# V rounded straight out of PSUM, and b_v carried through W_o into b_o, in a cross-attention + FFN kernel

## The chip, the cores and the metric

One core of one Trainium2 chip runs the whole program. The metric is device microseconds of that core for one execution. Engines are named as in the profile: PE is TensorE (matmuls; PEld its weight loads), DVE is VectorE, ACT is ScalarE, POOL is GpSimd, SP is SyncE, which issues most DMAs. Each engine runs its own instructions strictly in program order and waits on semaphores for the others.

## The reference

Sixteen batches of 128 tokens with 256 features go through one layer. Cut to what matters:

```python
x = x + out_proj(softmax(Q K^T / 4) V)      # Q from layernorm(x), K and V from ctx; 16 heads of 16
#   Q = ln(x) @ w_q.T + b_q;  K = ctx @ w_k.T + b_k;  V = ctx @ w_v.T + b_v
#   out_proj(a) = a @ w_o.T + b_o
h = square(relu(ln(x) @ W_fc.T));  y = h @ W_proj.T
x = x + (number of spikes in 5 steps of mem = 0.9*mem + y - (mem > 1)) / 5
```

The spikes are thresholds on y, so the products before them must be nearly exact in float32. The kernel therefore writes each operand as a sum of low-precision parts (for V three bf16 parts, for Q and K three as well, for the activations and weights a high and a low part) and multiplies the parts. Each row of softmax sums to one, so a constant added to V comes out of the attention unchanged: attention(V + b_v) = attention(V) + b_v.

## The kernel before, in words

**Tiling.** The 16 batches form eight groups g = 0 to 7 of two batches (GB = 2, 256 tokens). Per group there are: a transpose of the normalised x on PE (`p_t`), projections Q and K (`p_mm`; Q of the first three groups uses `p_y`) and V (`p_mm`), an attention over four quarters of four heads for each of the two batches, the output projection, and the FFN in four slices of 256 hidden features.

**Order.** All engines walk the same list of time slots, `for u in QUARTERS`, one slot for each quarter of a batch, so eight slots to a group. Tables of numbers (`T_V`, `T_XB` and so on, lines 91 to 105) say in which slot a step of group g stands: V's projection of group g stands at u = T_V + 8g = -10 + 8g. Within one slot each engine's steps stand in the order of its code. The order is thus written by hand and a step late on one engine holds up whatever stands behind it there. Below, "slot 7" means u modulo 8 = 7, and so on.

**V before.** PE projects ctx into `p_mm` in slot 6 (line 860). In slot 7 DVE adds the bias, `v_rest = p_mm + bias_v` (line 677), and with that has freed `p_mm`; ACT then rounds `v_rest` to bf16 into V's first part (line 503). POOL subtracts that part from `v_rest` in slot 0 (line 411), ACT rounds the rest into V's second part in slot 1 (line 513), and POOL subtracts again, into the third part, in slot 2 (line 416).

**What stands around it.** In slot 6 PE transposes the next group's normalised x into `p_t` (line 764) and ACT copies it out rounded, `xt_hi` (line 553), then normalises two batches (line 462 twice). In slot 7 ACT does the exponential of a quarter (line 475), a square of the FFN (line 482, from group 4 on) and only then V's first part. In slot 7 DVE takes a row maximum (line 663), `v_rest`, and then `xt_lo`, the low part of the transposed x (line 703), which is the last reader of `p_t`. PE's transposes of the attention output in slot 7 (line 869) write `p_t` and so wait for `xt_lo` (`free(t_reader)`, line 867). Behind them on PE, in its own order, stands everything else.

**b_o.** POOL adds `b_o` to X once for each group in slot 7 (line 425, T_XB = -1).

**Warm-up.** PE runs matmuls of no use on an identity matrix (lines 770 and 774) in the early slots, where it has little other work.

Of the kernel before, what the change touches and what calls it, by code (L numbers as in the profile page):

```python
# [40 lines left out]
def xattn_ffn_program(nc, x, ctx_t, wq_t, wk_t, wv_t, wo_t, wfc_t, wproj_t, qk_bias, b_v, b_o, out):  # L41
# [54 lines left out]
    T_V, T_XB = -10, -1  # L96
# [36 lines left out]
    with ctx:  # L133
# [51 lines left out]
        bias_v = sb("bias_v", [P, D], F32)  # L185
# [22 lines left out]
        p_t_bf = p_t[:, :].bitcast(BF16)  # L208

# [19 lines left out]
        bias_qk_in, bias_v_in, bias_o_in = sem("bias_qk_in"), sem("bias_v_in"), sem("bias_o_in")  # L229
        w_hi_done = {n: sem(f"w_hi_{n}") for n, _, _ in w_sizes[0:5]}  # L230
# [12 lines left out]
        v_done, v_a, v_r, v_r2, v_b, v_c = (sem(n) for n in ("v_done", "v_a", "v_r", "v_r2", "v_b", "v_c"))  # L243
# [21 lines left out]
        def _(sp):  # L265
# [21 lines left out]
            sp.dma_start(bias_v[:, :], b_v.partition_broadcast(P)).then_inc(bias_v_in, 16)  # L287
# [3 lines left out]
            for u in QUARTERS:  # L291
                for kind in range(KINDS):

                    g = group_at(u, T_QK[kind] + 2)
                    if g is not None:
                        if g == QKB - 1:

                            for n, _, _ in w_sizes[0:4]:
                                sp.wait_ge(w_hi_done[n], 1)
                                sp.wait_ge(w_lo_done[n], 1)  # L300
                        if g >= QKB:

                            sp.wait_ge(st_done, GQ * (g - QKB + 1))
                        for part, ready in enumerate((qk_a[kind], qk_b[kind], qk_c[kind])):

                            sp.wait_ge(ready, C * (g + 1) if part == 0 else g + 1)
                            for r, p in enumerate(PART_ROWS[kind]):
                                if p == part:

                                    dst = (Q, K)[kind][r:ROWS:BLOCKS, g % QKB, :, :]  # L310
                                    sp.dma_start(dst.rearrange("d (h m) t -> d h (m t)", m=C),
                                                 parts[:, kind, part, :, :].rearrange("p m t -> p (m t)"))\
                                        .then_inc(stacked[kind], 16)
                g = group_at(u, T_CTX + 2)
                if g is not None and g + 1 < G:
                    load_ctx(g + 1)
                if u == T_QK[0] + 2:

                    load_w("o", wo_t)
                    load_w("fc", wfc_t)  # L320
                    load_w("proj", wproj_t)
                g = group_at(u, T_FIN)
                if g is not None:
                    sp.wait_ge(fin_done, g + 1)
                    sp.dma_start(out[GB * g:GB * (g + 1), :, :].rearrange("b s d -> s b d"),
                                 X[:, GB * g:GB * (g + 1), :]).then_inc(out_done, 16)
# [3 lines left out]
        def _(pool):  # L330
# [47 lines left out]
            for u in QUARTERS:  # L378
# [27 lines left out]
                g = group_at(u, T_V + 2)  # L406
                if g is not None:

                    pool.wait_ge(v_a, g + 1)
                    rest = v_rest[:, :, :].rearrange("p k (h d) -> p k h d", h=H)  # L410
                    nc.gpsimd.tensor_tensor(rest, rest, V[:, g % VB, :, :, 0:DH], ALU.subtract).then_inc(v_r2, 1)
                g = group_at(u, T_V + 4)
# [6 lines left out]
                if g is not None:  # L419
                    if g == 0:  # L420
                        pool.wait_ge(bias_o_in, 16)

                    pool.wait_ge(xn_done, GB * (g + 1))
                    xs = X[:, GB * g:GB * (g + 1), :]
                    nc.gpsimd.tensor_tensor(xs, xs, bias_o[:, :].unsqueeze(1).to_broadcast([P, GB, D]),
                                            ALU.add).then_inc(xb_done, 1)
# [25 lines left out]
        def _(act):  # L452
# [15 lines left out]
            for u in QUARTERS:  # L468
# [27 lines left out]
                rest = v_rest[:, :, :].rearrange("p k (h d) -> p k h d", h=H)  # L496
                g = group_at(u, T_V + 1)
                if g is not None:
                    act.wait_ge(v_r, g + 1)
# [3 lines left out]
                    copy(V[:, g % VB, :, :, 0:DH], rest).then_inc(v_a, 1)  # L503
# [6 lines left out]
                g = group_at(u, T_V + 3)  # L510
                if g is not None:
                    act.wait_ge(v_r2, g + 1)
                    copy(V[:, g % VB, :, :, DH:2 * DH], rest).then_inc(v_b, 1)
# [75 lines left out]
        def _(dve):  # L589
# [51 lines left out]
            for u in QUARTERS:  # L641
# [29 lines left out]
                if g is not None:  # L671
                    if g == 0:
                        dve.wait_ge(bias_v_in, 16)
                    dve.wait_ge(v_done, g + 1)
                    if g:
                        dve.wait_ge(v_c, g)
                    nc.vector.tensor_tensor(v_rest[:, :, :], p_mm[:, :].rearrange("p (k d) -> p k d", k=GB),
                                            bias_v[:, :].unsqueeze(1).to_broadcast([P, GB, D]),
                                            ALU.add).then_inc(v_r, 1)
# [57 lines left out]
                if u == T_QK[0] + 1:  # L737
                    split_lo("v", 0)
                if u == T_WO + 1:
                    split_lo("o", 0)  # L740
# [4 lines left out]
        def _(pe):  # L745
# [30 lines left out]
            for u in QUARTERS:  # L776
# [88 lines left out]
                if n is not None:  # L865
# [5 lines left out]
                    t_reader = (ot_lo, n + 1)  # L871
                n = batch_at(u, T_OP)
# [117 lines left out]
```

## Time and profile before

| what | value |
|---|---|
| median of the runs | 274.62 us (274.38 to 274.86, 2 runs) |
| the profiled execution | 277.08 us |
| its span, first to last instruction | 275.3 us |
| mean granted TensorE clock in it | 0.94 of 2.4 GHz |
| PE busy | 241.5 us, 88% |
| DVE, ACT, POOL busy | 195.1, 150.9 and 142.7 us |

The profiled execution is one run of its own; 1.8 us of it lie outside the span, and it is 2.5 us above the median. Times in rows are microseconds from the start of the span, durations of one instruction too. Consecutive instructions of one engine overlap a little in the records (a row of 0.67 us is followed by the next one 0.60 us later). A bracket at the end of a row gives the engine's idle time before it and what ended it. Granted clock 1.00 is 2.4 GHz and 0.50 is 1.2 GHz.

### The profile page before, as it was taken

The numbers are of one execution on the slowest core, as the hardware profiler recorded it, in microseconds if no ns is written. First come the engines' busy times: TensorE is split into PE (matmuls) and PEld (weight loads), VectorE is DVE, ScalarE is ACT, GpSimd is POOL, SyncE is SP. The second block draws the span as 40 slices with busy tenths as digits, with TensorE's granted clock in tenths as the row PEclk, the third lists the DMA queues.
The fourth block names the chain that finished last, engine by engine and source line by source line (L and its number), as shares of the span: only waits on it lengthen the run. The fifth ranks groups of instructions, "written<-read, shape, count | busy, mean of one in ns | idle before, by whom it ended". The sixth has DMA issues, their size and how long they took to land.

```text
span 275.3 us, 6337 instructions
## 1 busy us (share of the span) xinstructions
PE 241.5 (88%) x2424; PEld 223.3 (81%) x2424; DVE 195.1 (71%) x353; ACT 150.9 (55%) x297; POOL 142.7 (52%) x215
## 2 busy tenths in 40 slices
PE   6679759758687899999999999999989999999990
PEld 6579649758587799998899889989889889999980
DVE  2695665987575957667988798789869868654505
ACT  4552555562555764767656765656555556345430
POOL 7359963929197456727573758374926513111000
PEclk9959977768797999999999999999999999999998
DMA  6999752321331134022403340323010010010111
GB/s 195 322 224 323 203 148 57 105 78 41 97 88 53 46 92 135 27 68 67 118 17 100 83 113 1 101 70 107 4 39 4 0 42 4 0 38 2 38 38 38
DMA packets 23949, 22.88 MB, mean 83 GB/s; under 512 B 2928, under 2 KB 23664, under 8 KB 23920
## 3 DMA queue, kind: packets, MB, share of 16 engines
q1 hardware_dynamic: 23104, 22.29, 28.2%
q8 instruction: 19, 0.31, 0.5%
q10 hardware_dynamic: 816, 0.20, 0.3%
q14 instruction: 10, 0.08, 0.1%
HBM read 7.60 MB, written 2.10 MB: 35 GB/s over the span
## 4 chain that ended last, share of the span: by engine, by line
PE 53%; DVE 25%; issue 7%; POOL 6%; DMA 4%; ACT 2%; SPq 2%; ACTq 0%; DVEq 0%; POOLq 0%
PE p_y L827 15%; PE p_mm L755 5%; DVE row_max L663 5%; PE p_g L755 4%; PE p_g L756 4%; PE p_g L757 4%; PE p_mm L757 4%; PE p_mm L756 4%; DVE prob L714 3%; PE p_s L904 3%; DVE spikes L623 3%; PE p_st L789 3%; DVE qk_rest L688 3%; DMA X<-x 3%; DVE att L649 2%
## 5 line engine op out<-in xcount | busy, mean ns | idle before, releaser
L827 PE MATMUL p_y<-w_proj_raw,h_act 128*128 128x256 f32 x256 | 61.6, 384 | 0.0
L663 DVE TENSOR_REDUCE row_max<-p_s 128x4 f32<-128x512 f32 x52 | 35.5, 682 | 25.0 <-PE p_s L904 25.0
L475 ACT ACTIVATE prob<-p_st 128x512 f32<-128x512 f32 x64 | 38.1, 596 | 27.0 <-PE p_st L789 23.2
L827 PEld LDWEIGHTS p_y<-w_proj_raw,h_act 128*128 128x128 f32 x256 | 46.2, 190 | 5.0
L755 PE MATMUL p_g<-x_hi,w_fc_hi 128*128 128x256 f32 x128 | 39.3, 307 | 0.0
L396 POOL TENSOR_TENSOR prob<-prob 128x512 f16<-128x512 f32 x32 | 35.9, 1121 | 5.9 <-ACT prob L475 5.9
L386 POOL TENSOR_SCALAR m_rest<-row_max 128x16 f32<-128x16 f32 x16 | 4.1, 254 | 64.9 <-DVE row_max L663 64.8
L756 PE MATMUL p_g<-x_lo,w_fc_hi 128*128 128x256 f32 x128 | 36.1, 282 | 0.0
L757 PE MATMUL p_g<-x_hi,w_fc_lo 128*128 128x256 f32 x128 | 36.1, 282 | 0.0
L714 DVE TENSOR_TENSOR prob<-prob 128x512 f16<-128x512 f32 x32 | 31.6, 987 | 0.0
L522 ACT ACTIVATE h_act<-p_g 128x512 f32<-128x512 f32 x32 | 19.1, 595 | 21.2 <-PE p_g L757 20.5
L789 PE MATMUL p_st<-Q,K 99*128 99x128 bf16 x256 | 26.1, 227 | 2.3 <-ACT prob L475 1.5
L623 DVE SCALAR_TENSOR_TENSOR spikes<-y_in,spikes 128x512 f32<-128x512 f32 x32 | 27.2, 851 | 0.4
L755 PEld LDWEIGHTS p_g<-x_hi,w_fc_hi 128*128 128x128 f32 x128 | 24.3, 190 | 0.3
L756 PEld LDWEIGHTS p_g<-x_lo,w_fc_hi 128*128 128x128 f32 x128 | 24.4, 191 | 0.1
L757 PEld LDWEIGHTS p_g<-x_hi,w_fc_lo 128*128 128x128 f32 x128 | 24.3, 190 | 0.0
L904 PE MATMUL p_s<-K,Q 96*128 96x128 bf16 x208 | 20.9, 224 | 3.9 <-DMA Q<-parts 2.6
L929 PE MATMUL p_o<-V,prob 128*128 128x49 bf16 x256 | 22.4, 188 | 1.5 <-POOL prob L396 0.9
L432 POOL TENSOR_TENSOR parts<-qk_rest,parts 128x512 bf16<-128x512 f32 x16 | 21.6, 1366 | 1.0 <-ACT parts L454 1.0
L931 PE MATMUL p_o<-V,prob 128*128 128x49 bf16 x256 | 22.0, 185 | 0.0
L929 PEld LDWEIGHTS p_o<-V,prob 128*128 128x128 bf16 x256 | 18.6, 98 | 2.1 <-POOL prob L396 1.1
L482 ACT ACTIVATE h_act<-h_act 128x512 f32<-128x512 f32 x32 | 20.1, 627 | 0.2
(106 smaller groups left out, 619.0 us busy)
## 6 DMA issues: line engine op xcount, KB each, us to landing
K<-parts SPq DMA_DIRECT2D x48, 128.0 KB, 2.4
Q<-parts SPq DMA_DIRECT2D x48, 128.0 KB, 2.4
ctx_raw<-ctx_t SPq DMA_DIRECT2D x8, 256.0 KB, 2.5
out<-X SPq DMA_DIRECT2D x8, 256.0 KB, 2.1
X<-x SPq DMA_DIRECT2D x1, 1024.0 KB, 9.9
w_fc_raw<-wfc_t SPq DMA_DIRECT2D x1, 1024.0 KB, 5.6
w_proj_raw<-wproj_t SPq DMA_DIRECT2D x1, 1024.0 KB, 8.1
X<-x SPq DMA_DIRECT2D x1, 768.0 KB, 7.3
```

The source lines that it names most:

```text
L396: nc.gpsimd.tensor_tensor(prob_lo[:, i % PB, :], prob[:, i % PB, :], prob_hi[:, i % PB, :], ALU.subtract).then_inc(plo_pool_done, 1)
L475: nc.scalar.activation(prob[:, i % PB, :], p_st[:, :], ACT.Exp, scale=SCALE).then_inc(exp_done, 1)
L623: ins = nc.vector.scalar_tensor_tensor(out=spikes[:, :, :], in0=y_in[:, :, :], scalar=LEVELS[t], in1=spikes[:, :, :], op0=ALU.is_gt, op1=A ...
L663: nc.vector.tensor_reduce(row_max[:, n % 3, HQ * q:HQ * (q + 1)], scores(i), AX.X, ALU.max).then_inc(max_done, 1)
L714: nc.vector.tensor_tensor(prob_lo[:, i % PB, :], prob[:, i % PB, :], prob_hi[:, i % PB, :], ALU.subtract).then_inc(plo_done, 1)
L755: nc.tensor.matmul(dst, w[0], x[0], start=first, stop=False)
L756: nc.tensor.matmul(dst, w[0], x[1], start=False, stop=False)
L757: return nc.tensor.matmul(dst, w[1], x[0], start=False, stop=last)
L789: last = nc.tensor.matmul(p_st[:, S * h:S * (h + 1)], K[0:ROWS_M, g % QKB, HQ * q + h, S * k:S * (k + 1)], Q[0:ROWS_M, g % QKB, HQ * q + h ...
L827: last = nc.tensor.matmul(p_y[:, k, :], h_act[:, buf, j, toks], W_raw["proj"][:, 2 * i + j, :], start=2 * i + j == 0 and k == 0, stop=2 * ...
L904: last = nc.tensor.matmul(scores(i)[:, h, :], Q[0:ROWS, g % QKB, HQ * q + h, S * k:S * (k + 1)], K[0:ROWS, g % QKB, HQ * q + h, S * k:S * ...
L929: nc.tensor.matmul(p_heads[:, bank, h, :], prob_hi[:, i % PB, S * j:S * (j + 1)], v, start=True, stop=False)
```

## The change

`b_v` is no longer added to V. Once, PE multiplies a broadcast copy of `b_v` with W_o (two float32 matmuls of 128x256 into `p_mm`), and DVE adds the product to `b_o`. ACT rounds V's first part straight from PSUM; DVE then forms `v_rest = p_mm - V's first part` (that was POOL's subtraction and DVE's addition before). ACT's second rounding moves from slot 1 to slot 0, POOL's remaining subtraction from slot 2 to slot 1, and POOL's addition of `b_o` from slot 7 to slot 1 two slots later. `p_mm` is still freed by `v_r`, DVE's instruction.

```diff
-    T_V, T_XB = -10, -1
+    T_V, T_XB = -10, 1
...
-        bias_v = sb("bias_v", [P, D], F32)
+        bias_v = sb("bias_v", [P, C], F32)
+        bias_v_wide = sb("bias_v_wide", [P, C, P], F32)
...
-            sp.dma_start(bias_v[:, :], b_v.partition_broadcast(P)).then_inc(bias_v_in, 16)
+            for c in range(C):
+                sp.dma_start(bias_v[:, c:c + 1], b_v.rearrange("(c p o) -> c p o", c=C, o=1)[c, :, :]).then_inc(bias_v_in, 16)
...
# GpSimd
-                g = group_at(u, T_V + 2)
-                if g is not None:
-
-                    pool.wait_ge(v_a, g + 1)
-                    rest = v_rest[:, :, :].rearrange("p k (h d) -> p k h d", h=H)
-                    nc.gpsimd.tensor_tensor(rest, rest, V[:, g % VB, :, :, 0:DH], ALU.subtract).then_inc(v_r2, 1)
-                g = group_at(u, T_V + 4)
+                g = group_at(u, T_V + 3)
...
-                        pool.wait_ge(bias_o_in, 16)
+                        pool.wait_ge(bias_o_done, 1)
...
# ScalarE
                 g = group_at(u, T_V + 1)
                 if g is not None:
+                    act.wait_ge(v_done, g + 1)
+                    if g >= VB:
+
+                        act.wait_ge(pv_done, GQ * (g - VB + 1))
+                    copy(V[:, g % VB, :, :, 0:DH], p_v).then_inc(v_a, 1)
+                g = group_at(u, T_V + 2)
+                if g is not None:
                     act.wait_ge(v_r, g + 1)
-                    if g >= VB:
-
-                        act.wait_ge(pv_done, GQ * (g - VB + 1))
-                    copy(V[:, g % VB, :, :, 0:DH], rest).then_inc(v_a, 1)
+                    copy(V[:, g % VB, :, :, DH:2 * DH], v_rest[:, :, :].rearrange("p k (h d) -> p k h d", h=H))\
+                        .then_inc(v_b, 1)
...
-                g = group_at(u, T_V + 3)
-                if g is not None:
-                    act.wait_ge(v_r2, g + 1)
-                    copy(V[:, g % VB, :, :, DH:2 * DH], rest).then_inc(v_b, 1)
...
# VectorE
                 g = group_at(u, T_V + 1)
                 if g is not None:
-                    if g == 0:
-                        dve.wait_ge(bias_v_in, 16)
-                    dve.wait_ge(v_done, g + 1)
+
                     if g:
                         dve.wait_ge(v_c, g)
-                    nc.vector.tensor_tensor(v_rest[:, :, :], p_mm[:, :].rearrange("p (k d) -> p k d", k=GB),
-                                            bias_v[:, :].unsqueeze(1).to_broadcast([P, GB, D]),
-                                            ALU.add).then_inc(v_r, 1)
+                    dve.wait_ge(v_a, g + 1)
+                    nc.vector.tensor_tensor(v_rest[:, :, :].rearrange("p k (h d) -> p k h d", h=H), p_v,
+                                            V[:, g % VB, :, :, 0:DH], ALU.subtract).then_inc(v_r, 1)
+                if u == T_WO + 2:
+
+                    dve.wait_ge(bias_o_in, 16)
+                    dve.wait_ge(bias_product, 1)
+                    nc.vector.tensor_tensor(bias_o[:, :], p_mm[:, 0:D], bias_o[:, :], ALU.add).then_inc(bias_o_done, 1)
...
+                if u == T_WO:
+
+                    dve.wait_ge(bias_v_in, 16 * C)
+                    nc.vector.tensor_copy(bias_v_wide[:, :, :],
+                                          bias_v[:, :].unsqueeze(2).to_broadcast([P, C, P])).then_inc(bias_wide_done, 1)
...
# TensorE
+                if u == T_WO + 1:
+
+                    pe.wait_ge(w_in["o"], 16)
+                    pe.wait_ge(bias_wide_done, 1)
+                    free(mm_reader)
+                    for c in range(C):
+                        last = nc.tensor.matmul(p_mm[:, 0:D], bias_v_wide[:, c, :], W_raw["o"][:, c, :],
+                                                start=c == 0, stop=c == C - 1)
+                    last.then_inc(bias_product, 1)
+                    mm_reader = (bias_o_done, 1)
```

Line numbers in rows of the order belong to each program itself; the changed program's differ by a few.

ScalarE before, around slot 7 of group 5 (`xt_hi` closes slot 6; `V<-v_rest` is V's first part):

```order
L454 ACTIVATE xt_hi<-p_t 128x512
L462 ACTIVATE xn<-X,shift,rstd 128x256 x2
L475 ACTIVATE prob<-p_st 128x512
L482 ACTIVATE h_act<-h_act 128x512
L454 ACTIVATE V<-v_rest 128x32x16
L454 ACTIVATE att_hi<-p_t 128x256
L454 ACTIVATE ctx_hi<-ctx_raw 128x512
L475 ACTIVATE prob<-p_st 128x512
L522 ACTIVATE h_act<-p_g 128x512
```

ScalarE of the changed program, the same place:

```order
L453 ACTIVATE xt_hi<-p_t 128x512
L461 ACTIVATE xn<-X,shift,rstd 128x256 x2
L474 ACTIVATE prob<-p_st 128x512
L481 ACTIVATE h_act<-h_act 128x512
L453 ACTIVATE V<-p_mm 128x32x16
L453 ACTIVATE att_hi<-p_t 128x256
L453 ACTIVATE ctx_hi<-ctx_raw 128x512
L474 ACTIVATE prob<-p_st 128x512
L453 ACTIVATE V<-v_rest 128x32x16
L521 ACTIVATE h_act<-p_g 128x512
```

The first part of V keeps its place, fifth behind `xt_hi`, and reads `p_mm` instead of `v_rest`; the second part now follows in slot 0.

VectorE of the changed program around slot 7 of group 5 (before, the third row was `L677 TENSOR_TENSOR v_rest<-p_mm,bias_v 128x512` and the others stood as here):

```order
L662 TENSOR_REDUCE row_max<-p_s 128x4
L675 TENSOR_TENSOR v_rest<-p_mm,V 128x512
L705 TENSOR_TENSOR xt_lo<-p_t,xt_hi 128x512
L716 TENSOR_TENSOR prob<-prob 128x512
L622 SCALAR_TENSOR_TENSOR spikes<-y_in,spikes 128x512
```

`xt_lo` stands behind `v_rest` in both; `v_rest` now reads V's first part, which ScalarE writes.

TensorE of the changed program in u = -2 to 0 (`Q` is the memory in which W_o lies unsplit; without the third row this is the order before):

```order
L921 MATMUL p_s<-K,Q 128x128 x4
L771 MATMUL p_t<-ident,xn 128x128 x4
L885 MATMUL p_mm<-Q,bias_v_wide 128x256 x2
L781 MATMUL p_o<-ident_bf 128x120 x8
L921 MATMUL p_g<-K,Q 128x128 x4
L796 MATMUL p_st<-Q,K 128x128 x4
```

The product of the bias stands ahead of the last scores of the second batch.

## Rows read from the trace of the kernel before

**Rows 1.** Busy us by stretch (from:to and length, engines, clock, DMA share, GB/s).

```profile
49.00:56.00 7.00, 5.10 (x48) 4.51 (x45) 6.92 (x8) 4.00 (x10) 6.60 (x6) 0.76 0.38 104
140.00:160.00 20.00, 19.79 (x203) 18.16 (x203) 16.46 (x30) 12.72 (x27) 13.81 (x21) 1.00 0.30 87
```

**Rows 2.** Waits of the span: who waited for whom, us, times, longest.

```profile
ACT V L454 <- POOL v_rest L411: 9.3, 7, 2.5
...
PE p_t L869 <- DVE xt_lo L703: 4.9, 4, 2.5
```

**Rows 3.** Timeline, slot 7 of group 0: start, length, engine, line, instruction.

```profile
19.63 0.65 ACT L454 ACTIVATE V<-v_rest 128x512 bf16<-128x512 f32 x1
19.76 0.69 DVE L703 TENSOR_TENSOR xt_lo<-p_t,xt_hi 128x512 fp32r<-128x512 f32 x1 [0.64 <-ACT xt_hi L454]
...
21.15 0.91 DVE L613 BATCH_NORM_AGGREGATE mean_var<-stats 128x2 f32<-128x6 f32 x12
...
22.14 1.15 POOL L411 TENSOR_TENSOR v_rest<-v_rest,V 128x512 f32<-128x512 f32 x1
...
23.38 0.25 POOL L351 TENSOR_SCALAR var_eps<-mean_var 128x12 f32<-128x12 f32 x1
```

**Rows 4.** Timeline of ACT, slots 6 and 7 of group 5.

```profile
134.60 0.60 ACT L454 ACTIVATE xt_hi<-p_t 128x512 fp32r<-128x512 f32 x1 [1.75 <-PE p_t L764]
...
137.08 0.65 ACT L454 ACTIVATE V<-v_rest 128x512 bf16<-128x512 f32 x1
```

**Rows 5.** Timeline of DVE, the same place.

```profile
133.37 1.76 DVE L623 SCALAR_TENSOR_TENSOR spikes<-y_in,spikes 128x512 f32<-128x512 f32 x1
...
135.66 0.67 DVE L677 TENSOR_TENSOR v_rest<-p_mm,bias_v 128x512 f32<-128x512 f32 x1
136.25 0.67 DVE L703 TENSOR_TENSOR xt_lo<-p_t,xt_hi 128x512 fp32r<-128x512 f32 x1
...
137.49 0.68 DVE L623 SCALAR_TENSOR_TENSOR spikes<-y_in,spikes 128x512 f32<-128x512 f32 x1
```

**Rows 6.** Timeline of PE, the same place.

```profile
134.63 1.95 PE L827 MATMUL p_y<-w_proj_raw,h_act 128*128 128x256 f32 x8
137.07 0.41 PE L869 MATMUL p_t<-ident,att 128*128 128x128 f32 x2 [0.50 <-DVE xt_lo L703]
```

**Rows 7.** Timeline of ACT: V's first part in groups 2, 3 and 4.

```profile
57.38 0.66 ACT L454 ACTIVATE V<-v_rest 128x512 bf16<-128x512 f32 x1 [0.33 <-DVE v_rest L677]
...
83.59 0.65 ACT L454 ACTIVATE V<-v_rest 128x512 bf16<-128x512 f32 x1
...
110.76 0.65 ACT L454 ACTIVATE V<-v_rest 128x512 bf16<-128x512 f32 x1
```

**Rows 8.** Timeline of PE: the transposes behind it in groups 2, 3 and 4.

```profile
58.10 0.66 PE L869 MATMUL p_t<-ident,att 128*128 128x128 f32 x2 [2.45 <-DVE xt_lo L703]
...
83.25 0.41 PE L869 MATMUL p_t<-ident,att 128*128 128x128 f32 x2 [1.42 <-DVE xt_lo L703]
...
110.09 0.38 PE L869 MATMUL p_t<-ident,att 128*128 128x128 f32 x2
```

**Rows 9.** Timeline of ACT and DVE, slot 7 of group 7.

```profile
189.51 0.62 ACT L482 ACTIVATE h_act<-h_act 128x512 f32<-128x512 f32 x1
...
190.34 0.67 DVE L677 TENSOR_TENSOR v_rest<-p_mm,bias_v 128x512 f32<-128x512 f32 x1
```

**Rows 10.** Busy us by stretch, behind two waits of PE (the clock is the last but two).

```profile
58.10:60.00 1.90, 1.90 (x19) 1.84 (x20) 1.07 (x2) 1.21 (x3) 0.00 (x0) 0.50 0.00 0
85.40:88.50 3.10, 3.00 (x18) 2.94 (x19) 0.47 (x2) 0.57 (x2) 2.76 (x7) 0.50 0.02 5
```

**Rows 11.** Timeline of PE, scores behind Q's last transfer for group 1.

```profile
38.64 0.61 PE L904 MATMUL p_s<-K,Q 96*128 96x128 bf16 x4 [2.62 <-DMA Q<-parts]
```

**Rows 12.** Timeline of ACT and PE, slots 1 to 3 after group 2's V.

```profile
66.56 0.67 ACT L454 ACTIVATE V<-v_rest 128x512 bf16<-128x512 f32 x1 [1.16 <-POOL v_rest L411]
...
70.68 0.36 PE L755 MATMUL p_mm<-xt_hi,w_q_hi 128*128 128x256 f32 x1 [1.40 <-DVE qk_rest L688]
```

More of the change, by code:

```diff
@@ L208, in xattn_ffn_program @@
         p_t_bf = p_t[:, :].bitcast(BF16)
+        p_v = p_mm[:, :].rearrange("p (k h d) -> p k h d", k=GB, h=H)
         def p_qk(kind, g, m):
@@ L229, in xattn_ffn_program @@
         bias_qk_in, bias_v_in, bias_o_in = sem("bias_qk_in"), sem("bias_v_in"), sem("bias_o_in")
+        bias_wide_done, bias_product, bias_o_done = sem("bias_wide_done"), sem("bias_product"), sem("bias_o_done")
         w_hi_done = {n: sem(f"w_hi_{n}") for n, _, _ in w_sizes[0:5]}
@@ L242, in xattn_ffn_program @@
             [sem(n + k) for k in ("_q", "_k")] for n in ("done", "part_a", "rest", "part_b", "part_c", "stacked"))
-        v_done, v_a, v_r, v_r2, v_b, v_c = (sem(n) for n in ("v_done", "v_a", "v_r", "v_r2", "v_b", "v_c"))
+        v_done, v_a, v_r, v_b, v_c = (sem(n) for n in ("v_done", "v_a", "v_r", "v_b", "v_c"))
         s_done, max_done, msplit_done = sem("s_done"), sem("max_done"), sem("msplit_done")
@@ L300, in _ @@
                                 sp.wait_ge(w_lo_done[n], 1)
+                            sp.wait_ge(bias_product, 1)
                         if g >= QKB:
@@ L495, in _ @@
                         copy(parts[:, kind, 1, :, :], qk_rest[:, kind, :, :]).then_inc(qk_b[kind], 1)
-                rest = v_rest[:, :, :].rearrange("p k (h d) -> p k h d", h=H)
                 g = group_at(u, T_V + 1)
                 if g is not None:
-                    act.wait_ge(v_r, g + 1)
+                    act.wait_ge(v_done, g + 1)
                     if g >= VB:
                         act.wait_ge(pv_done, GQ * (g - VB + 1))
-                    copy(V[:, g % VB, :, :, 0:DH], rest).then_inc(v_a, 1)
+                    copy(V[:, g % VB, :, :, 0:DH], p_v).then_inc(v_a, 1)
+                g = group_at(u, T_V + 2)
+                if g is not None:
+                    act.wait_ge(v_r, g + 1)
+                    copy(V[:, g % VB, :, :, DH:2 * DH], v_rest[:, :, :].rearrange("p k (h d) -> p k h d", h=H))\
+                        .then_inc(v_b, 1)
                 n = batch_at(u, T_OT)
```

## The prediction

> **What bounds the kernel now.** I read the busy table by stretch first, then the list of waits, then the timelines of ACT, DVE and PE around V's slot 7 in each group. The stretches show two regimes [rows 1]. Up to about 98 us PE has gaps (5.10 of 7 us busy in the stretch shown, while DVE is busy for 6.92); from then on PE is busy 19.79 of 20 us and the clock is 1.00, so every wait added to PE there is paid in full, and every wait taken from another engine is worth nothing. In the list of waits the change aims at the first row: ACT sat 9.3 us in seven waits for POOL's subtraction [rows 2]. But ACT and POOL have room, and the row says only that ACT was idle. The row to look at is the second: PE waited 4.9 us, four times, before the transposes of the attention output, for DVE's `xt_lo`. That chain runs through V's slot 7. PE's transposes write `p_t`, whose last reader is `xt_lo`, and `xt_lo` stands on DVE right behind `v_rest`. Whatever delays `v_rest` delays PE.
>
> **The new wait.** Before, `v_rest` needed only the V matmuls, long done. Now it needs ACT's rounding of V's first part, and the order shows that this rounding keeps its place: behind `xt_hi`, two normalisations, an exponential and a square. In group 5, ACT starts `xt_hi` at 134.60 as soon as PE has the transposed x, and comes to V's part at 137.08, with no idle time between [rows 4]. So 137.08 is ACT's own pace, not a wait for DVE, and it will hold. DVE did `v_rest` at 135.66 and `xt_lo` at 136.25 to 136.92, and PE started 0.15 us later, at 137.07, after 0.50 us of waiting [rows 5, 6]. With the change the chain is: start of V's part + 0.65 (it), + 0.03 (the hand-over to DVE, an estimate), + 0.60 (`v_rest`, from its start to the next start), + 0.67 (`xt_lo`), + 0.15 to PE. That is V's start + 2.10 us. What is queued behind the waiting DVE instruction is `xt_lo`, then the probabilities' low part; behind PE's waiting transposes stands all of PE's work.
>
> The five groups in which `xt_lo` stands there, by V's start + 2.10 against PE's start [rows 4, 6, 7, 8]:
> - group 2: ACT was free at 57.38 - 0.33 = 57.05, so 59.15 against 58.10: +1.05
> - group 3: 83.59 gives 85.69 against 83.25: +2.44
> - group 4: 110.76 gives 112.86 against 110.09: +2.77
> - group 5: 137.08 gives 139.18 against 137.07: +2.11
> - group 6 repeats group 5 27.3 us later (V's part at 164.39, PE at 164.42): +2.07
>
> Their sum is 10.44 us. I take the shift as kept, not recovered: after it PE, DVE and the att chain move together, and PE has no other wait to give up in these stretches beyond a few tenths. Group 7 has no `xt_lo` (no next group): ACT's square starts at 189.51, V's part some 0.52 later, so `v_rest` can start near 190.71 instead of 190.34 [rows 9], +0.37, which goes through the low part of att to PE. That makes 10.81.
>
> **What the change takes away.** POOL's subtraction (seven or eight times 1.15 us or more) goes, and with it ACT's wait in slot 1. Where PE is not full this can reach PE: after group 2, ACT waited 1.16 us for POOL, and the exponential and the K chain behind it ended in PE's wait of 1.40 us at 70.68 [rows 12]. Of that I count 0.6 us; the rest stays, since DVE stands in the same chain. The ends are 0 and 1.4 us. At the start the chain of the last finished work ran through POOL's subtraction at 22.14 [rows 3], and one would book 1.15 us. But the next instruction there, at 23.38, also needs DVE's statistics, which ended at 22.06. DVE now waits for ACT's copy of 19.63 to 20.28; `xt_lo` moves from 19.76 to 20.91, and the statistics end at 23.2. So the gain is below 0.1 us: I take 0.
>
> POOL's addition of b_o leaves slot 7, where it stretched DVE's spike instruction to 1.76 us against 0.68 for the same one at 137.49 [rows 5]. That brings DVE to `v_rest` about 1 us sooner, where it now only waits longer for ACT: 0. In slot 1 POOL has V's last subtraction, b_o and the probabilities in place of the subtraction, the probabilities and V's: three operations for three, so about the same stretch for DVE, between -0.4 and +0.5 us a group where PE is full; I take 0.
> The Trainium skill, page "SBUF — State Buffer", section "Who interferes with whom", has the rule for it: a VectorE instruction with two SBUF inputs is blocked by a GpSimd instruction that reads SBUF, one with a PSUM input is not. The 1.76 against 0.68 agrees; by that rule alone the change frees DVE at eight places and would be a gain.
>
> **What it adds once.** Two float32 matmuls of 128x256: eight of that kind took 1.95 us [rows 6], so about 0.5 us, up to 1 us at half clock; they wait for group 1's `v_rest`. ACT's copy for it ended about 35.6, DVE about 36.3, so the product is there by 37 and the scores and warm-ups behind it by 38. PE stood waiting until 38.64 for Q's transfer [rows 11]: hidden. DVE's two small operations fall in the same gap. POOL's split of the maxima comes some 2 us later and then just meets K of group 2; between 0 and +1.5 us, I take 0. The second small DMA for b_v (about 0.5 us of issue on SP) stands ahead of the last part of x only, against fewer bytes: 0, within ±0.3.
>
> **The clock.** Each stall is one gap of 2.6 to 2.8 us on PE where there was 0.5 or none. In the trace a gap of 2.45 us was followed by a clock of 0.50, and gaps of 1.42 and 0.76 close together by 0.50 again, for the 3.1 us shown [rows 8, 10]. Some 3.4 us at half rate of a full PE cost 1.7 us. Groups 4, 5 and 6 can each pay that; I take two of three, 3.4 us; the ends are 0 and 5.1, and 3 more if such stretches are twice as long.
> The Trainium skill, "TensorE: Matmul & The Clock Gate", section "Loop structure matters more than you think", says that a copy out of PSUM on VectorE between groups of matmuls does not break PE's warmth. By that the clock would stay at 1.00 behind these stalls, which is the third case below; the 0.50 behind a wait for DVE speaks against relying on it.
>
> **Sum.** 10.44 + 0.37 - 0.6 + 3.4 = 13.6 us. On the profiled execution that is 277.08 + 13.6 = 290.7; on the median 274.62 + 13.6 = 288.2 us, +5.0%. I state it on the median. A measurement of this kernel can tell about 2% (5.5 us) from no change.
>
> **Cases and chances.**
> 1. Stalls and some half clock, 288.2 us (286 to 290): 0.53.
> 2. Stalls and early disturbance: POOL's later split of the maxima holds up K of group 2 by 1.5 us and the half-rate stretches all come, or come double: 10.2 + 5.1 + 1.5 = 16.8, 291.4 us and somewhat more. 0.12. For it: the thin margin at 41 us.
> 3. Stalls, the clock stays at 1.00: 274.62 + 10.2 = 284.8 us. 0.22. For it: one gap for itself in a long full stretch is not shown in this trace.
> 4. The stalls are largely recovered, because ACT reaches V's part earlier than now (the exponential ahead of it is not late, and ACT loses its 2 us wait in slot 1): 1 us a group left, 279 us. 0.09. Against it: ACT's start is set by PE's transposes 2.5 us earlier, with no idle time to lose.
> 5. Not slower: POOL's path decides. If DVE, once rid of POOL's b_o in slot 7, and ACT meet so that V's copy is off PE's path, the removed subtraction pays 1.15 us at the start, 1.4 us at 70 us and little later: 272 us. It decides only if ACT's copy ends before about 135.7 in group 5; it ends at 137.73. 0.04.
>
> The range 280.5 to 293 takes in cases 1 to 3 and leaves out most of 4 and 5. Faster by over 2% has 0.01, within 2% 0.09 (cases 5 and half of 4), slower 0.90.
>
> **What would show it.** Right: PE's waits for `xt_lo` grow from 4.9 us in four to about 15 us in five or more, DVE's new idle time ahead of `v_rest` is put down to ACT's V, the start of V's part still lies 2.5 us behind `xt_hi`, ACT's wait for POOL is gone, and the granted clock falls to 0.50 for some us behind two of the stalls past 100 us. The statistics at 23 us come no earlier. Wrong: if V's copy starts within 1 us of `xt_hi`, if PE's gap in slot 7 stays at 0.5 us, or if the period from one group's V to the next stays at 27.3 us.

## The result and the profile after

| | before | changed |
|---|---|---|
| median of the runs | 275.37 us (10 runs) | 292.66 us (11 runs) |
| ratio, 95% interval | 1 | 1.062 (1.058 to 1.066) |
| profiled execution | 277.08 us | 293.83 us |
| its span | 275.3 us | 292.0 us |
| granted clock, mean | 0.94 | 0.917 |

The change is 17.3 us slower by the medians and 16.7 us by the two spans. The forecast was +13.6 us (288.2 us, 280.5 to 293), so 292.66 us lies 0.3 us inside its upper end. Here and below medians are over all runs, and ratios leave out the runs of a slower state that any kernel can fall into.

The page of the changed kernel, busy time by engine:

```profile
PE 247.1 (85%) x2428; PEld 228.9 (78%) x2428; DVE 188.1 (64%) x355; ACT 152.0 (52%) x297; POOL 133.6 (46%) x207
```

POOL is 9.1 us less busy and DVE 7.0 us less than before; ACT is 1.1 us busier and PE 5.6 us, though PE's work is the same but for four records. The kernel is slower although two engines were relieved. Its busy time by stretch, the same two as in [rows 1]:

```profile
49.00:56.00 7.00, 5.32 (x57) 4.77 (x54) 6.91 (x10) 4.11 (x9) 6.11 (x8) 0.76 0.40 108
140.00:160.00 20.00, 17.35 (x166) 16.25 (x165) 14.42 (x24) 10.26 (x20) 10.19 (x14) 0.91 0.19 53
```

The first is as it was. In the second PE falls from 19.79 to 17.35 us of 20, and the clock from 1.00 to 0.91: that is where a full PE got holes. Who waited for whom says which holes they are, beside [rows 2]:

```profile
DVE v_rest L675 <- ACT V L453: 18.8, 8, 3.2
...
PE p_t L876 <- DVE xt_lo L705: 15.3, 5, 3.9
```

ACT's 9.3 us of waiting for POOL's subtraction is gone, as the change meant. In its place DVE waits 18.8 us for ACT, and PE's wait for `xt_lo` grew from 4.9 to 15.3 us. Slot 7 of group 5 in the changed kernel, by the timelines of ACT, of DVE and of PE, against [rows 4 to 6]:

```profile
143.75 0.60 ACT L453 ACTIVATE xt_hi<-p_t 128x512 fp32r<-128x512 f32 x1 [1.76 <-PE p_t L771]
144.24 1.08 ACT L461 ACTIVATE xn<-X,shift,rstd 128x256 f32<-128x256 f32 x2
145.22 0.58 ACT L474 ACTIVATE prob<-p_st 128x512 f32<-128x512 f32 x1
145.70 0.62 ACT L481 ACTIVATE h_act<-h_act 128x512 f32<-128x512 f32 x1
146.22 0.61 ACT L453 ACTIVATE V<-p_mm 128x512 bf16<-128x512 f32 x1
```

```profile
143.11 0.68 DVE L662 TENSOR_REDUCE row_max<-p_s 128x4 f32<-128x512 f32 x1
146.94 0.69 DVE L675 TENSOR_TENSOR v_rest<-p_mm,V 128x512 f32<-128x512 f32 x1 [3.15 <-ACT V L453]
147.54 0.68 DVE L705 TENSOR_TENSOR xt_lo<-p_t,xt_hi 128x512 fp32r<-128x512 f32 x1
```

```profile
143.77 1.95 PE L834 MATMUL p_y<-w_proj_raw,h_act 128*128 128x256 f32 x8
148.37 0.66 PE L876 MATMUL p_t<-ident,att 128*128 128x128 f32 x2 [2.65 <-DVE xt_lo L705]
```

Read it from the bottom up. PE is done with `p_y` and stands 2.65 us for `xt_lo`; DVE had stood 3.15 us idle ahead of `v_rest`; ACT came to V 2.47 us after `xt_hi` (146.22 - 143.75), working without a gap, exactly as it did before (137.08 - 134.60 = 2.48). The data for V had long been in PSUM: PE's last matmul for it ended at 142.8, 3.4 us before ACT came. PE's row is 0.66 us long and not 0.41: the clock has dropped. The other groups, against [rows 8], on PE's timeline:

```profile
60.42 0.66 PE L876 MATMUL p_t<-ident,att 128*128 128x128 f32 x2 [3.46 <-DVE xt_lo L705]
...
87.21 0.66 PE L876 MATMUL p_t<-ident,att 128*128 128x128 f32 x2 [3.92 <-DVE xt_lo L705]
...
117.82 0.66 PE L876 MATMUL p_t<-ident,att 128*128 128x128 f32 x2 [2.65 <-DVE xt_lo L705]
```

and the clock behind the waits of groups 4, 5 and 6 (the last but two of each row):

```profile
117.30:120.70 3.40, 2.88 (x24) 2.85 (x25) 2.04 (x4) 1.90 (x4) 0.73 (x3) 0.53 0.02 5
148.00:151.40 3.40, 3.03 (x24) 3.00 (x25) 3.06 (x6) 2.04 (x4) 0.96 (x3) 0.53 0.00 0
178.70:182.10 3.40, 3.10 (x25) 3.08 (x26) 2.98 (x6) 2.05 (x4) 1.03 (x3) 0.54 0.00 0
```

The same places in the kernel before, behind gaps of 0, 0.50 and 0.54 us:

```profile
110.10:113.50 3.40, 3.40 (x40) 3.39 (x39) 1.41 (x4) 3.16 (x7) 1.65 (x6) 1.00 0.02 5
137.10:140.50 3.40, 3.40 (x39) 3.39 (x40) 2.71 (x6) 2.49 (x6) 1.34 (x4) 1.00 0.00 0
164.40:167.80 3.40, 3.38 (x39) 3.39 (x40) 2.71 (x6) 2.50 (x6) 1.35 (x4) 1.00 0.00 0
```

**Where the 16.7 us are.** Put PE's same instruction in the two traces side by side and take the growth of its wait for `xt_lo` out of each step:

| PE's mark | before | after | difference | step | of it, longer wait | rest |
|---|---|---|---|---|---|---|
| scores of u = 0 | 38.64 | 40.66 | +2.02 | +2.02 | 0 | +2.02 |
| slot 7, group 2 | 58.10 | 60.42 | +2.32 | +0.30 | +1.01 | -0.71 |
| slot 7, group 3 | 83.25 | 87.21 | +3.96 | +1.64 | +2.50 | -0.86 |
| slot 7, group 4 | 110.09 | 117.82 | +7.73 | +3.77 | +2.65 | +1.12 |
| slot 7, group 5 | 137.07 | 148.37 | +11.30 | +3.57 | +2.15 | +1.42 |
| slot 7, group 6 | 164.42 | 179.00 | +14.58 | +3.28 | +2.11 | +1.17 |
| end of the span | 275.3 | 292.0 | +16.7 | +2.1 | 0 | +2.1 |

The longer waits sum to 10.42 us. The rest, 6.3 us, is +2.0 by the first mark (where the product stands), -1.6 up to group 3, and +5.8 from there on. Of these 5.8 us, 1.1 is the step to group 4: from 86.8 us on the clock was at half for 6.8 us, where it was for 3.4 us before, from 85.1 on. The steps of group 5, of group 6 and the last each hold one of the half-rate stretches shown above, together 3.6 us by experiment 4. And 0.7 us stands at the very end, in the transfer of the last output, first before and then after:

```profile
out<-X SPq DMA_DIRECT2D x1, 256.0 KB, 2.1
```

```profile
out<-X SPq DMA_DIRECT2D x1, 256.0 KB, 2.9
```

It is as long in the kernel of experiment 1, so it belongs to the changed program and not to the wait. In both a transfer of instructions falls in this stretch that the kernel before does not have there; that it is the cause is not shown.

### The profile page after: what moved, and what is told of

Its sections match the earlier page's. It is cut to its first block, busy times and chain, and to the rows that moved or that the text cites. A ratio compares the mean times of both kernels' runs of the same rounds, so it can differ in the third digit from the quotient of the medians.

```text
span 292.0 us, 6343 instructions
## 1 busy us (share of the span) xinstructions
PE 247.1 (85%) x2428; PEld 228.9 (78%) x2428; DVE 188.1 (64%) x355; ACT 152.0 (52%) x297; POOL 133.6 (46%) x207
## 4 chain that ended last, share of the span: by engine, by line
PE 71%; DVE 13%; ACT 7%; issue 5%; DMA 1%; POOL 1%; SPq 0%; ACTq 0%; DVEq 0%; POOLq 0%
PE p_y L834 16%; PE p_mm L762 6%; PE p_mm L764 5%; PE p_g L762 5%; PE p_mm L763 5%; PE p_g L763 5%; PE p_g L764 5%; PE p_s L921 4%; PE p_st L796 4%; PE p_o L781 4%; PE p_t L771 3%; DVE qk_rest L690 2%; ACT xn L461 2%; DVE row_max L662 2%; PE p_o L946 2%
## 5 line engine op out<-in xcount | busy, mean ns | idle before, releaser
L762 PE MATMUL p_g<-x_hi,w_fc_hi 128*128 128x256 f32 x128 | 40.6, 317 | 0.0
L763 PE MATMUL p_g<-x_lo,w_fc_hi 128*128 128x256 f32 x128 | 37.0, 289 | 0.0
L716 DVE TENSOR_TENSOR prob<-prob 128x512 f16<-128x512 f32 x32 | 28.4, 887 | 0.0
L762 PEld LDWEIGHTS p_g<-x_hi,w_fc_hi 128*128 128x128 f32 x128 | 25.6, 200 | 0.3
L763 PEld LDWEIGHTS p_g<-x_lo,w_fc_hi 128*128 128x128 f32 x128 | 25.6, 200 | 0.1
L764 PEld LDWEIGHTS p_g<-x_hi,w_fc_lo 128*128 128x128 f32 x128 | 25.2, 197 | 0.0
L946 PE MATMUL p_o<-V,prob 128*128 128x49 bf16 x256 | 23.2, 191 | 1.5 <-POOL prob L401 0.9
L622 DVE SCALAR_TENSOR_TENSOR spikes<-y_in,spikes 128x512 f32<-128x512 f32 x32 | 23.7, 741 | 0.4
L921 PE MATMUL p_s<-K,Q 96*128 96x128 bf16 x208 | 22.3, 234 | 1.4 <-DVE row_max L662 1.4
L948 PE MATMUL p_o<-V,prob 128*128 128x49 bf16 x256 | 22.6, 188 | 0.0
L655 DVE TENSOR_TENSOR X<-p_mm,X 128x256 f32<-128x256 f32 x16 | 6.8, 424 | 21.9 <-PE p_mm L764 21.9
```

Of the source, the lines that this page charges most:

```text
L622: ins = nc.vector.scalar_tensor_tensor(out=spikes[:, :, :], in0=y_in[:, :, :], scalar=LEVELS[t], in1=spikes[:, :, :], op0=ALU.is_gt, op1=A ...
L716: nc.vector.tensor_tensor(prob_lo[:, i % PB, :], prob[:, i % PB, :], prob_hi[:, i % PB, :], ALU.subtract).then_inc(plo_done, 1)
L762: nc.tensor.matmul(dst, w[0], x[0], start=first, stop=False)
L763: nc.tensor.matmul(dst, w[0], x[1], start=False, stop=False)
L764: return nc.tensor.matmul(dst, w[1], x[0], start=False, stop=last)
L921: last = nc.tensor.matmul(scores(i)[:, h, :], Q[0:ROWS, g % QKB, HQ * q + h, S * k:S * (k + 1)], K[0:ROWS, g % QKB, HQ * q + h, S * k:S * ...
```

## The experiments

There are eight kernels, three of which were run a second time. They ran in three sessions, each on another chip, and each with the kernel before beside them, whose median was 275.23 us (e1, e2, e3 and e5), 277.90 us (e4, e6, e7 and e8) and 276.48 us (e9, e10 and e11). Times of different sessions therefore compare to some 2 us only; the ratios to the kernel before compare within a session.

**1. Round V one slot earlier on ScalarE (e1_v_early).**

```diff
 # ScalarE, slot 7
-                g = group_at(u, T_V + 1)
-                if g is not None:
-                    act.wait_ge(v_done, g + 1)
...
-                    copy(V[:, g % VB, :, :, 0:DH], p_v).then_inc(v_a, 1)
 # ScalarE, slot 6, ahead of the copy of the transposed x
+                g = group_at(u, T_V)
+                if g is not None:
+                    act.wait_ge(v_done, g + 1)
...
+                    copy(V[:, g % VB, :, :, 0:DH], p_v).then_inc(v_a, 1)
                 g = group_at(u, T_XT)
```

> Changed kernel, but ScalarE rounds V's first part in slot 6, ahead of xt_hi, where it sat idle 1.75 us waiting for TensorE, instead of fifth behind it in slot 7. Theory (VectorE's new wait for this rounding holds xt_lo and with it TensorE's transposes): TensorE's waits for xt_lo (15.3 us in five) fall to about 4 us or less, no half clock past 100 us, the one-off bias product also comes 1.5 us earlier; 271 to 276 us, at or a little below the kernel before. Rival (the loss comes from GpSimd's moved addition or from p_mm being held longer by two readers in turn): stays at 288 to 293 us.

Measured: 267.36 us against 275.23, ratio 0.970 (0.964 to 0.977). With one copy in another place on ScalarE the change is no longer a loss of 6% but a gain of 3%. That is 4 us below the expected 271 to 276 us, so the gain was not foreseen. The timelines of ACT and of DVE in slots 6 and 7 of group 5 of this kernel:

```profile
123.70 0.63 ACT L453 ACTIVATE V<-p_mm 128x512 bf16<-128x512 f32 x1 [0.83 <-PE p_mm L764]
124.62 0.60 ACT L453 ACTIVATE xt_hi<-p_t 128x512 fp32r<-128x512 f32 x1 [0.30 <-PE p_t L771]
125.12 1.08 ACT L461 ACTIVATE xn<-X,shift,rstd 128x256 f32<-128x256 f32 x2
```

```profile
124.61 0.67 DVE L675 TENSOR_TENSOR v_rest<-p_mm,V 128x512 f32<-128x512 f32 x1
125.25 0.69 DVE L705 TENSOR_TENSOR xt_lo<-p_t,xt_hi 128x512 fp32r<-128x512 f32 x1
```

The copy now fills the 1.75 us that ACT spent idle ahead of `xt_hi`; its idle time is 0.83 + 0.30 us instead, and `xt_hi` is no later for it. DVE finds V ready. PE's list of waits holds two for `xt_lo`, 2.8 us, both before 80 us. From one group's `v_rest` to the next the kernel takes 26.4 us (98.24, 124.61, 151.03), where the kernel before took 27.4 and the changed one 30.6. The rival, that the moved addition or `p_mm` held by two readers in turn is the loss, falls: both are in this kernel.

Where the gain over the kernel before comes from is less clear. In the profiled execution, the fastest of its four, `v_rest` of group 4 stands 10.0 us earlier than before (98.24 against 108.22) and that of group 7 12.9 us earlier (177.47 against 190.34), so most of the gain was made in the first 100 us, where the clock was at half for 3.4 us instead of 31. In the kernel's second run (e9_early_again) the clock was at half for 10 us there, and 5.6 us were gained by group 4. The other part is about 1 us a group behind it; experiments 6 and 7 look at that.

**2. xt_lo ahead of v_rest on VectorE (e2_xt_first).**

```diff
 # VectorE, slot 7
+                g = group_at(u, T_XT + 1)
+                if g is not None:
+                    dve.wait_ge(xt_hi_done, g + 1)
+                    nc.vector.tensor_tensor(xt_lo[:, :, :], ...
                 g = group_at(u, T_V + 1)
                 if g is not None:
...
-                g = group_at(u, T_XT + 1)
```

> Changed kernel, but VectorE does xt_lo ahead of v_rest in slot 7; V's rounding on ScalarE stays where it is. Theory: TensorE's transposes no longer wait behind V, so the 15.3 us of waits for xt_lo fall to about 3 us; but all that stands behind v_rest on VectorE (probabilities, row maxima, att_lo) is still late by 1 to 1.5 us, so about 1 us a group comes back as a wait of the output projection for att_lo; 279 to 284 us. Rival (TensorE waits for p_mm or for the softmax, not for xt_lo): 290 us or more.

Measured: 281.34 us against 275.23, ratio 1.023 (1.018 to 1.029), as expected. About 11 of the 17 us go. What is left is the same lateness at the next place, by PE's waits:

```profile
PE p_mm L762 <- DVE att_lo L667: 7.3, 5, 2.0
...
PE p_t L876 <- DVE xt_lo L672: 3.4, 2, 2.1
```

DVE still waits for V in slot 7, now with `att_lo` behind it: 7.3 us in five waits. Reordering the waiting engine moves the wait, while experiment 1 removes its cause.

**3. The wait alone, in the kernel before (e5_wait_only).**

```diff
                     if g:
                         dve.wait_ge(v_c, g)
+                    if 4 <= g <= 6:
+                        dve.wait_ge(sq_done, FI * (g - 4) + 3)
```

> The kernel before with one wait more: in groups 4, 5 and 6 VectorE's v_rest in slot 7 also waits for ScalarE's square of the same slot, which ends 0.55 us before V's rounding would. Nothing of the change is in it. Theory: v_rest at 110.9, 137.2 and 164.5 us, TensorE's transposes later by 2.2, 1.6 and 1.5 us, and three half-rate stretches at 1.2 to 1.4 us each if gaps of 2.1 us suffice for them: 275.4 + 5.3 = 280.7, or up to 284.5 with the clock. Rival (a wait of VectorE there is absorbed, since VectorE is busy only 82% of the time): 275 to 277 us.

Measured: 284.70 us against 275.23, ratio 1.035 (1.027 to 1.042), +9.5 us for three waits and none of the change. PE's gap was 2.17 us in all three groups (0, 0.50 and 0.54 before). So a wait of DVE there is not absorbed, though DVE is busy only 82% of the time in these stretches. The clock behind the three equal gaps, by stretch:

```profile
111.70:115.10 3.40, 3.40 (x39) 3.39 (x40) 1.61 (x4) 1.99 (x4) 1.61 (x6) 1.00 0.02 5
141.20:144.60 3.40, 3.40 (x20) 3.40 (x18) 1.78 (x4) 1.33 (x4) 2.12 (x6) 0.51 0.00 0
171.90:175.30 3.40, 3.40 (x19) 3.40 (x18) 1.28 (x3) 1.10 (x3) 2.62 (x7) 0.51 0.00 0
```

The same gap was followed by full clock once and by half clock twice; PE got 39 records into 3.4 us at the one and 20 or 19 at the other. By PE's marks in slot 7 (81.43, 111.70, 140.38 and 170.57 us here) the two cases can be priced. From group 4 to group 5, with the clock at 1.00 behind the gap, the kernel takes 1.70 us more than before, and the gap grew by 1.67: a gap is paid once and in full. From group 5 to group 6, with half clock, it takes 2.84 us more for a gap grown by 1.63, so this stretch cost 1.2 us; from group 6 to the end it takes 1.15 us more.

The gaps explain 2.17 + 1.67 + 1.63 = 5.5 us of the 9.5, and the two half-rate stretches 2.4. Another 1.1 us lies between 81.43 and 96.71, ahead of the first added wait, where the clock was at half for 6.8 us, from 83.1 on, and in the kernel before for 3.4; why it stayed down for longer is open. Together they are about the 9.1 us that the profile shows from group 3's mark on. Up to group 3 this execution was 1.8 us ahead of the profiled one of the kernel before, which is itself 1.9 us above its median here.

**4. The gap filled with matmuls of no use (e3_filler).**

```diff
                 n = batch_at(u, T_OT)
                 if n is not None:
+                    if group_at(u, T_V + 1) in (4, 5, 6):
+                        warm(48)
```

> Changed kernel with 48 matmuls of no use (bf16, 120 columns; eight of them take 0.43 us at full clock, so 2.6 us) on TensorE ahead of the waiting transposes of groups 4, 5 and 6. They fill the gap and change nothing else. If the idle gap is what halves the clock there, the three half-rate stretches go and the time falls by 3 x 1.2 to 1.4, about 3.8 us, to 289. If the clock falls for another reason, or costs nothing, the time stays at 292.7 or rises by the filler's excess.

Measured: 289.71 us against 275.23, ratio 1.051 (1.043 to 1.059): 3.0 us under the changed kernel by medians, where 3.8 were expected. The interval just touches that of the changed kernel (1.058 to 1.066), which ran in another session; the traces decide. PE's timeline in group 5:

```profile
143.02 2.68 PE L781 MATMUL p_o<-ident_bf 128*128 128x120 bf16 x48
145.83 0.41 PE L878 MATMUL p_t<-ident,att 128*128 128x128 f32 x2
```

and the clock behind it and behind its like in groups 4 and 6:

```profile
117.00:120.40 3.40, 3.40 (x43) 3.39 (x41) 1.60 (x4) 2.53 (x5) 1.93 (x6) 1.00 0.01 2
146.00:149.40 3.40, 3.40 (x41) 3.38 (x41) 2.68 (x6) 2.54 (x5) 1.47 (x5) 1.00 0.02 5
175.00:178.40 3.40, 3.26 (x42) 3.11 (x39) 3.02 (x6) 2.34 (x5) 1.06 (x3) 1.00 0.00 0
```

The matmuls do nothing useful and take PE's time, yet the kernel is faster: the delay stays, the clock is 1.00 behind it three times out of three, and group 4 to group 5 takes 29.15 us from mark to mark (116.68 to 145.83) where it took 30.55, group 5 to group 6 29.58 where it took 30.63, and group 6 to the end 111.89 where it took 113.00. So the half clock was caused by the idle gap, and the three stretches cost 1.40 + 1.05 + 1.11 = 3.6 us by the marks, 3.0 us by the medians.

**5. Without the bias product (e4_no_product, e8_early_no_product).** Both leave out the matmuls of `b_v` with W_o, the wait of the transfers for them and the sum into `b_o`, so `b_v` is missing from their result; the first edits the changed kernel, the second the kernel of experiment 1. Of the edit only the matmuls' place is shown.

```diff
-                if u == T_WO + 1:
+                if False:
 
                     pe.wait_ge(w_in["o"], 16)
```

> Changed kernel without the two matmuls of b_v with W_o and without adding their product to b_o (b_v is left out of the result). Theory: the product stood 2.6 us behind v_rest and took 1.84 us at half clock, and pushed the scores of u = 0 from 38.6 to 40.7; without it they are back at Q's transfer and the time falls by 1.5 to 2.5 us, to about 290.5. Rival (hidden behind Q's transfer, as the prediction had it): no change, 292.7.

> e1_v_early without the matmuls of b_v with W_o and without adding their product (b_v is left out of the result). With V rounded early the product came at 32.98 us and took 0.94 us, and the scores of u = 0 waited for Q's transfer again, so it should be hidden here: 267.4 within 1 us. If it is not: 265 to 266.

Measured: 292.61 us for the first, against 292.66 with the product, and 268.12 us for the second, against 267.36 and 269.68 in the two runs of the kernel with it. By the times the product costs nothing that can be seen, but they are a coarse measure: the ratios to the kernel before are 1.058 with an interval of 1.037 to 1.078, and 0.971 (0.960 to 0.981). For the second kernel "hidden" was expected, and held. By the trace it is not hidden in the changed kernel; PE's timeline there:

```profile
36.37 2.05 PE L885 MATMUL p_mm<-Q,bias_v_wide 128*128 128x256 f32 x4 [2.60 <-DVE v_rest L675]
38.21 1.01 PE L781 MATMUL p_o<-ident_bf 128*128 128x120 bf16 x8
39.01 0.63 PE L921 MATMUL p_g<-K,Q 96*128 96x128 bf16 x4
...
40.66 0.63 PE L921 MATMUL p_s<-K,Q 96*128 96x128 bf16 x4
```

PE stood 2.6 us for `v_rest`, the product took 1.84 us at half clock (36.37 to 38.21), and the scores of u = 0 began at 40.66, without waiting for Q's transfer as in [rows 11]. Without the product they waited for it again:

```profile
39.22 0.61 PE L919 MATMUL p_s<-K,Q 96*128 96x128 bf16 x4 [2.40 <-DMA Q<-parts]
```

so 1.4 us sooner, of which 0.5 us were left at group 2's transposes (59.97 against 60.42). The expectation of 1.5 to 2.5 us off the time failed: either it is given back on the way, or the early clock, which differs from one execution to the next, covers it. Which, these runs do not tell.

**6. What GpSimd's relief is worth (e6_pool_op_back, and again as e10_pool_op_back2 beside e9_early_again).** The kernel of experiment 1 with one subtraction of 128x512 more on POOL in slot 0.

```diff
+                g = group_at(u, T_V + 2)
+                if g is not None:
+                    pool.wait_ge(v_r, g + 1)
+                    nc.gpsimd.tensor_tensor(v_extra[...], v_rest[...], V[:, g % VB, :, :, 0:DH], ALU.subtract)
```

> The kernel with V rounded in slot 6 (e1_v_early), plus one subtraction of 128x512 on GpSimd in slot 0 of every group, the size and the place of the one that the change removed, into memory that nobody reads. It tells what GpSimd's relief is worth once the wait is gone. If the relief is the gain over the kernel before, the time rises from 267.4 by 3 to 8 us towards 275; if GpSimd has room, by under 1.5 us, and the gain comes from VectorE's order and the clock.

> e1_v_early once more, on the chip and in the call of the next two, since its comparisons with them came from different calls in which the kernel before stood at 275.2 and at 277.9 us. Expected: 267.4 within 1.5 us, 2.5 to 3.5% under the kernel before.

> e6_pool_op_back again, beside e9_early_again. In its profile two of the periods past 130 us are 1.1 us longer than in e1_v_early, with TensorE waiting for qk_rest. If that is the worth of GpSimd's relief: 3 to 4.5 us above e9. If the 4 us between the two calls were the chip's early clock alone: within 1 us of e9.

Measured: 271.55 us in the first session, ratio 0.981 (0.964 to 0.998), without experiment 1's kernel beside it (the one without the product, e8_early_no_product, had 0.971 there, 0.960 to 0.981); in the second 270.70 against 269.68 us, with ratios to the kernel before of 0.978 (0.972 to 0.984) and 0.972 (0.966 to 0.978). Experiment 1's gain of 3% thus repeated, at a time 2.3 us above the first and outside the 1.5 us expected. The extra operation costs 1.0 us by the medians and 1.5 by the ratios, not the 3 to 4.5 expected, and the intervals overlap: by the times alone it is not shown to cost anything. In the profiles it shows in two of the three full periods, from `v_rest` to `v_rest`: 26.35, 27.41 and 27.40 us with it, 26.35, 26.43 and 26.42 without. PE's waits say where, first with the extra operation, then without:

```profile
PE p_mm L769 <- DVE qk_rest L697: 6.0, 5, 1.6
```

```profile
PE p_mm L762 <- DVE qk_rest L690: 4.3, 3, 1.6
```

Two waits more, of 0.80 and 0.85 us, before the projection of Q. DVE is late with the rest of K there, not because of that instruction itself (0.86 us in both) but because one ahead of it ran beside POOL's low part of the probabilities, which the extra operation had pushed back. With the extra operation, and without:

```profile
140.79 1.25 DVE L743 TENSOR_TENSOR att<-att,inv_sum 128x256 f32<-128x256 f32 x1
```

```profile
141.11 0.41 DVE L736 TENSOR_TENSOR att<-att,inv_sum 128x256 f32<-128x256 f32 x1
```

**7. The addition of b_o back in slot 7 (e7_bo_back, and again as e11_bo_back2).** From group 1 on, in the kernel of experiment 1.

```diff
-                g = group_at(u, T_XB)
+                g = 0 if u == T_XB else group_at(u, T_XB - 2) or None
```

> e1_v_early with GpSimd's addition of b_o back in slot 7 from group 1 on (group 0 keeps slot 1). There it stretched VectorE's spike instruction to 1.76 us in the kernel before, ahead of v_rest and xt_lo. If that matters, TensorE's waits of 0.5 us for xt_lo in groups 5 and 6 return, and those at 53 and 75 us grow: 268.5 to 270. If not: 267.4 within 0.7 us.

> e7_bo_back again, beside e9_early_again. In its profile the 0.5 us waits for xt_lo at 135 and 162 us are back and the one at 58 us is 2.5 instead of 1.4 us. Expected from these: 2 to 3 us above e9, more where the early clock falls.

Measured: 271.99 us in the first session, ratio 0.980 (0.974 to 0.987), above the 268.5 to 270 expected; in the second 272.14 us beside 269.68, ratio 0.985 (0.980 to 0.991) beside 0.972 (0.966 to 0.978), 2.5 us slower by the medians, as expected. The spike instruction of DVE ahead of `v_rest` in group 5, first in e11_bo_back2, then in e9_early_again:

```profile
128.69 1.77 DVE L622 SCALAR_TENSOR_TENSOR spikes<-y_in,spikes 128x512 f32<-128x512 f32 x1
```

```profile
127.75 0.68 DVE L622 SCALAR_TENSOR_TENSOR spikes<-y_in,spikes 128x512 f32<-128x512 f32 x1
```

PE waited for `xt_lo` four times, 5.3 us in all, where e9_early_again has two and 4.1 us, and the periods are 27.4, 27.05 and 27.0 us instead of 26.4. Once V is ready in time, POOL's operation in slot 7 decides when DVE gets to `xt_lo`.

## Why the prediction was right, and where it was off

**The new wait: right in mechanism and size.** The step V's start + 2.10 us (2.15 in group 5: 146.22 to 148.37) gave five shifts with a sum of 10.44 us; the longer waits sum to 10.42. Group by group: 1.05, 2.44, 2.77, 2.11 and 2.07 were forecast, 1.01, 2.50, 2.65, 2.15 and 2.11 were measured. That no time is recovered held too. Experiment 3 shows that the wait is enough to slow the kernel, experiment 1 that the loss goes with it.

**What the change takes away.** At the start 0 was taken, against 1.15 us for the removed subtraction. The changed kernel's POOL timeline:

```profile
20.20 1.28 POOL L409 TENSOR_TENSOR ctx_lo<-ctx_raw,ctx_hi 128x512 fp32r<-128x512 f32 x1 [2.24 <-ACT ctx_hi L453]
22.57 0.25 POOL L356 TENSOR_SCALAR var_eps<-mean_var 128x12 f32<-128x12 f32 x1 [1.09 <-DVE mean_var L612]
```

POOL stood idle for 1.09 us in the place of the subtraction, waiting for DVE's statistics, as forecast. The instruction came 0.8 us sooner than in [rows 3], but 0.7 of it lies ahead of the change: V's matmuls of group 0 started at 14.84 instead of 15.31 us, the first of them ran at full clock, and ACT rounded V at 18.95 instead of 19.63. That leaves 0.1 us, as forecast.

Up to group 3 the rest of the table is -1.6 us where -0.6 was taken, and the wait from which the -0.6 was taken did not shorten: PE stood 1.40 us for `qk_rest` at 70.68 and stands 1.33 us at 73.10. What did go in this stretch is a wait of 0.85 us for ACT's exponential, at 68.88 before. That this term had the right sign is partly luck.

"b_o out of slot 7: 0" was right for the changed kernel only: DVE waits for ACT there and has no use for the room, while by experiment 7 the same relief is worth 2.5 us once the wait is gone. The removed subtraction is then worth about 1 us by experiment 6, which is within the noise of the times. No run tests "three operations for three in slot 1: 0" by itself.

**The product: "hidden" was the step that failed in the trace.** It was sized at 0.5 us, up to 1 at half clock, from the row of eight that took 1.95 us. But those eight records are four float32 matmuls, two records each; the product's two matmuls are the `x4` above, and took 1.84 us at half clock. PE's scores of u = 0 were 2.02 us later than before, of which 1.4 go when the product is left out. What of it reaches the end could not be measured (experiment 5). The neighbouring step, that POOL's later split of the maxima might hold up K of group 2 by up to 1.5 us and was taken at 0, shows as one wait of PE:

```profile
43.81 0.39 PE L762 MATMUL p_mm<-ctx_hi,w_k_hi 128*128 128x256 f32 x1 [0.55 <-POOL ctx_lo L409]
```

**The clock: right in mechanism, and right in sum by luck.** Two half-rate stretches of three were taken, at 1.7 us each, 3.4 us in all. All three came, at 1.05 to 1.40 us each, 3.6 us in all: too few stretches at too high a price. Before 100 us there was 3.4 us more of half clock than before (34.0 against 30.6), which the sum does not hold; the step to group 4 has 1.1 us more outside the wait, with 3.4 us more of half clock in it. The Trainium skill, "TensorE: Matmul & The Clock Gate", section "Loop structure matters more than you think", shows a copy out of PSUM on VectorE as no danger to PE's warmth where the next matmuls follow immediately. That is not the case here, and the third case of the prediction, which leaned on it, did not come: waits for VectorE of 2.65 us were followed by a clock of 0.53, 0.53 and 0.54. What counted was that PE stood idle, as experiment 4 shows.

**The sum.** 13.6 us were forecast, and 16.7 came in the spans. The longer waits are 10.4 us in both, so the rest was 6.3 us where 3.2 was forecast. The 3 us between them are +2.0 at the product's mark, where 0 was taken; -1.0 up to group 3 (-1.6 against -0.6); +1.1 in the step to group 4, with its longer stretch of half clock, and +0.7 for the last transfer, which the forecast does not have; and +0.2 for the three stretches. In size the result is the prediction's second case (16.8 us, given a chance of 0.12) and not its first (286 to 290 us, 0.53), but not by that case's terms: the three stretches came, cheaper than the 1.7 us each that it took, and of its 1.5 us for K a wait of 0.55 us is seen. How the rest splits below one microsecond is not settled.

## What to carry to other kernels

A change that lets engine B start from engine A's result, instead of from the data itself, puts B's slot behind everything that A does ahead of that result. Before taking it, read A's timeline back from the new producer to the last thing it waited for: here 2.5 us of other work, though the data lay ready, and idle time of 1.75 us just ahead of it that would have held the copy. Then ask who queues behind B. A relief elsewhere shows only once that wait is gone: the same change cost 6% with the copy in slot 7 and gained 3% with it in slot 6, though a part of that gain goes with a clock that fell less in the first 100 us.

## What the hardware showed that was not expected

- The same idle gap of 2.17 us on TensorE was followed by a clock of 1.00 in one group and of 0.51 in two of one execution (experiment 3). A gap does not decide the clock by its length alone.
- Idle time of TensorE filled with useless matmuls made the kernel 3.0 us faster by the medians (experiment 4).
- In these kernels a half-rate stretch behind one gap cost 1.05 to 1.4 us (experiments 3 and 4), and a gap without one cost its own length (1.70 us for 1.67).
- ScalarE's rounding took 0.61 to 0.63 us from PSUM and 0.65 us from SBUF, for 128x512 elements: reading PSUM straight costs nothing extra here.
